# GpSimd's operand copies in five short-head attentions: one round per unit, begun after the unit's limits are split

### What does this kernel compute?

```python
# L2_attn: 16 heads of 16, causal; L3_attn: the same without the causal mask
scores = jnp.einsum('bqhd,bkhd->bhqk', q, k) * scale
attn = jax.nn.softmax(scores, axis=-1)
o = jnp.einsum('bhqk,bkhd->bqhd', attn, v).reshape(B, S, H)
...
# L0_xattn, L3_xattn: 32 heads of 8, keys and values from the context, q and k rotated by position
logits = jnp.einsum('bqhd,bkhd->bhqk', q, k) * scale
w = jax.nn.softmax(logits, axis=-1)
attn = jnp.einsum('bhqk,bkhd->bqhd', w, v)
```

### What does the change do?

GpSimd's program is cut into two pieces, `score_operands(u)` (`QR`, `K1`) and `exponent_operands(u)` (`Q1`), each for one unit. It makes score operands of units 0 and 1 and exponent operands of unit 0 at the start. Then, for each u, it waits until unit u's limits are split, and makes score operands of unit u+2 and exponent operands of unit u+1. The number of elements copied is the same; with heads of 8 elements `QR` is copied in two halves. No other engine's program changes.

```diff
-            for b in range(B):
+            spread_heads = within.rearrange("p (h o) -> p h o", o=1).broadcast_to([P, per_row, P])
+
+            def score_operands(u):
+                b, c0 = u // per_b, (u % per_b) * span
                 t = slice(b * P, (b + 1) * P)
-                if b >= 2:
-
-                    pool.wait_ge(s.exponents_ready.sem, s.exponents_ready.at(last_of(b - 2)))
-                nc.gpsimd.tensor_copy(QR[:, b % 2, :, :], QT[:, :, t])
-                for c in range(DC):
-                    ins = nc.gpsimd.tensor_tensor(K1[:, b % 2, c, :, :], ...)
-                    ins.then_inc(s.operands_ready.up(), 1)
-                for c in range(DC):
-                    ins = nc.gpsimd.tensor_tensor(Q1[:, b % 2, c, :, :], ...)
-                    ins.then_inc(s.masked_ready.up(), 1)
+                nc.gpsimd.tensor_copy(QR[:, b % 2, c0:c0 + span, :], QT[:, c0:c0 + span, t])
+                for c in range(c0, c0 + span):
+                    nc.gpsimd.tensor_tensor(K1[:, b % 2, c, :, :], KT[:, c:c + 1, t].broadcast_to([P, per_row, P]), spread_heads, ALU.mult
+                                            ).then_inc(s.operands_ready.up(), 1)
+
+            def exponent_operands(u):
+                b, c0 = u // per_b, (u % per_b) * span
+                t = slice(b * P, (b + 1) * P)
+                for c in range(c0, c0 + span):
+                    nc.gpsimd.tensor_tensor(Q1[:, b % 2, c, :, :], QT[:, c:c + 1, t].broadcast_to([P, per_row, P]), spread_heads, ALU.mult
+                                            ).then_inc(s.masked_ready.up(), 1)
+
+            score_operands(0)
+            score_operands(1)
+            exponent_operands(0)
+            for u in range(U - 1):
+
+                pool.wait_ge(s.limits_ready.sem, s.limits_ready.at(u))
+                if u + 2 < U:
+                    score_operands(u + 2)
+                exponent_operands(u + 1)
```

More of the change, by code:

```diff
@@ L726, in _ @@
             nc.gpsimd.memset(pieces[:, :, :], 0.0).then_inc(s.values_spread.up(), 1)
-            for b in range(B):
+            spread_heads = within.rearrange("p (h o) -> p h o", o=1).broadcast_to([P, per_row, P])
+            def score_operands(u):
+                b, c0 = u // per_b, (u % per_b) * span
                 t = slice(b * P, (b + 1) * P)
-                if b >= 2:
-                    pool.wait_ge(s.exponents_ready.sem, s.exponents_ready.at(last_of(b - 2)))
-                nc.gpsimd.tensor_copy(QR[:, b % 2, :, :], QT[:, :, t])
-                for c in range(DC):
-                    ins = nc.gpsimd.tensor_tensor(K1[:, b % 2, c, :, :], KT[:, c:c + 1, t].broadcast_to([P, per_row, P]),
-                                                  within.rearrange("p (h o) -> p h o", o=1).broadcast_to([P, per_row, P]), ALU.mult)
-                    ins.then_inc(s.operands_ready.up(), 1)
-                for c in range(DC):
-                    ins = nc.gpsimd.tensor_tensor(Q1[:, b % 2, c, :, :], QT[:, c:c + 1, t].broadcast_to([P, per_row, P]),
-                                                  within.rearrange("p (h o) -> p h o", o=1).broadcast_to([P, per_row, P]), ALU.mult)
-                    ins.then_inc(s.masked_ready.up(), 1)
+                nc.gpsimd.tensor_copy(QR[:, b % 2, c0:c0 + span, :], QT[:, c0:c0 + span, t])
[16 more added lines that the diff above has]
+                exponent_operands(u + 1)
         @block.tensor
```

### Where does the old version spend its time?

How to read it: one execution, slowest core, us unless ns; L and a number is a source line. 1 busy time by engine, 2 the same in 40 slices (tenths; PEclk the granted TensorE clock), 3 DMA queues, 4 the chain that set the end, 5 groups by cost and what they waited for, 6 DMA issues and landing times. The chain is left out here.

```text
span 1858.0 us, 30112 instructions
## 1 busy us (share of the span) xinstructions
PE 1552.8 (84%) x11018; PEld 1122.7 (60%) x11070; DVE 1343.7 (72%) x2274; ACT 826.8 (44%) x1288; POOL 452.8 (24%) x515
## 2 busy tenths in 40 slices
PE   6899999999799897377788678889998768889863
PEld 5678888888695565122366435587775345746631
DVE  3299999999685765699688574557676843658687
ACT  3366667776323453544334321433334312515544
POOL 2233334444151430255113102310000001324200
PEclk8999999999899898688988989999999999998985
DMA  4000000000000000000010011010001310010000
GB/s 154 25 27 20 28 28 28 28 28 15 12 1 11 4 2 15 29 0 0 4 48 2 30 54 63 2 38 9 12 25 31 112 62 32 2 61 2 2 1 23
DMA packets 18150, 49.83 MB, mean 27 GB/s; under 512 B 2035, under 2 KB 8436, under 8 KB 16886
## 3 DMA queue, kind: packets, MB, share of 16 engines
q1 hardware_dynamic: 18038, 48.31, 7.7%
HBM read 47.26 MB, written 1.05 MB: 26 GB/s over the span
## 5 line engine op out<-in xcount | busy, mean ns | idle before, releaser
L2236 DVE SCALAR_TENSOR_TENSOR arena<-psum,arena 128x1016 f32<-128x1016 f32 (+2 forms) x240 | 303.5, 1265 | 36.0 <-ACT arena L2173 30.3
L903 DVE TENSOR_REDUCE limits<-psum 128x4 f32<-128x512 f32 (+2 forms) x256 | 148.2, 620 | 84.2 <-PE psum L758 51.6
L2082 PE MATMUL psum<-ssm_XT_hi,ssm_split 128*128 128x512 f32 x640 | 195.2, 408 | 11.5 <-POOL ssm_split L2041 5.8
L871 ACT ACTIVATE PT<-psum 128x1024 f32<-128x1024 f32 x112 | 108.6, 1021 | 116.3 <-PE psum L789 116.3
L2082 PEld LDWEIGHTS psum<-ssm_XT_hi,ssm_split 128*128 128x128 f32 x640 | 116.5, 192 | 36.7 <-POOL ssm_split L2041 10.7
L2173 ACT ACTIVATE arena<-psum,arena 128x1024 f32<-128x1024 f32 x80 | 89.1, 1114 | 106.5 <-PE psum L2082 105.1
L758 PE MATMUL psum<-K,QR 32*128 32x256 f32 (+1 forms) x320 | 119.7, 453 | 8.1 <-DVE limits L903 5.5
L2040 POOL TENSOR_TENSOR ssm_split<-arena,const 128x256 fp32r<-128x256 f32 x80 | 58.4, 730 | 199.2 <-PE psum L2082 196.3
L2082 PE MATMUL psum<-ssm_XT_lo,ssm_split 128*128 128x512 f32 x320 | 101.0, 397 | 0.0
L427 PE MATMUL psum<-const 128*128 128x512 bf16 x240 | 76.0, 429 | 18.5 <-PEq L610 5.0
L2927 POOL TENSOR_TENSOR fed<-dtx,b_all 128x1024 f32<-128x1024 f32 x16 | 67.3, 4206 | 83.0 <-DVE state L3004 51.6
(11 more groups left out here) (484 smaller groups left out, 3725.9 us busy)
## 6 DMA issues: line engine op xcount, KB each, us to landing
expert_mask<-in_expert_masks SPq DMA_DIRECT2D x32, 256.0 KB, 2.9
arena<-in_ssm_in SPq DMA_DIRECT2D x16, 384.0 KB, 2.9
arena<-in_L_xattn SPq DMA_DIRECT2D x1, 5120.0 KB, 16.0
arena<-in_ssm_in SPq DMA_DIRECT2D x16, 256.0 KB, 3.0
arena<-in_L_ffn SPq DMA_DIRECT2D x1, 2592.0 KB, 9.2
arena<-in_L_xattn SPq DMA_DIRECT2D x2, 1280.0 KB, 9.5
arena<-in_L_ffn SPq DMA_DIRECT2D x1, 2176.0 KB, 9.1
ssm_gated<-in_ssm_z SPq DMA_DIRECT2D x4, 512.0 KB, 6.1
```

The lines of the kernel that those rows point to most:

```text
L871: nc.scalar.activation(PT[:, u % 2, 2 * k:2 * k + 2, :, :].rearrange("p r h q -> p (r h q)"), p.psum[:, (2 + 2 * k) * 512:(4 + 2 * k) * 51 ...
L903: ins = nc.vector.tensor_reduce(limits[:, u % 2, r, :, k], score_bank(r)[:, :].rearrange("p (h k) -> p h k", h=4)[:, :, lo:hi], AX.X, ALU. ...
L2082: ins = nc.tensor.matmul(bank[tile_bank(r, tile) + half][:, :], w_part(tile, kw, c), x_part(kx, c, slice(half * 512, (half + 1) * 512)), s ...
L2236: ins = nc.vector.scalar_tensor_tensor(out[:, :, ago:], product[:, :, :P - ago], tap, out[:, :, ago:], ALU.mult, ALU.add)
```

### What were the times without the change?

| | |
|---|---|
| time, median of 3 (lowest to highest) | 1857.29 us (1857.21 to 1857.7) |
| span of the profiled execution | 1858.0 us |
| busy: PE, DVE, ACT, POOL | 84%, 72%, 44%, 24% |
| DVE maxima of the five attentions, L903 | 256 instructions, 148.2 us |
| idle of DVE just before L903 | 84.2 us, of it 51.6 us until PE L758 (scores) |

### What did the forecast say?

The prediction took each attention unit to be bound by a chain of scores, VectorE's maxima, split, TensorE's turn and next scores. Gains of 11.2 us (heads of 8), 5.5 (L2_attn, L3_attn) and zero (L1_xattn) sum to 16.7: 1840.6 us, range 1834 to 1847.

### Did it help?

Change in run time: -1.7%.

The changed kernel takes 1826.12 us (1825.41 to 1827.58, 4 runs) against 1857.26 us: a ratio of 0.9832, 95% interval 0.9818 to 0.9846, so 31.1 us less. The prediction was 1840.6 us (1834 to 1847). The two profiled executions in the table differ by 34.5 us, 3.4 more than the medians.

The account below looks back on a forecast made before the run.

Parts of the forecast that it names:

- a split waits for GpSimd, and that maxima out of PSUM do not: In the attentions, VectorE's split is lengthened by GpSimd copies (0.96 against 0.18 us for its subtraction); maxima from PSUM are not.
- GpSimd's round fits between two splits and operands are never late: A unit's round of 2.3 to 2.8 us should end before the next split, operands coming about a unit ahead.
- a disturbed split with heads of 8 costs 0.80 us, 7 times in two sublayers: L0_xattn and L3_xattn: two units take 8.92 us with one disturbed, 8.12 free; 11.2 us gained in all.
- L2_attn and L3_attn gain TensorE's idle time before the turn: Heads of 16: TensorE's idle before the turn, 0.23 us in L2_attn and 0.55 in L3_attn, 7 times each: 5.5 us.
- L1_xattn gains nothing: Put at zero: splits shorten, but the weight preparation behind them meets GpSimd's whole round, and TensorE's reads bound that stage.
- the sum: Gains of the five attentions added: 16.7 us in all, giving 1840.6 us.

### Why the direction was right and the size was not

A split is VectorE's pair of small instructions, a cast and a subtraction, that divides a unit's limits (the negated row maxima) into two bf16 parts; TensorE then turns the parts over, the turn. The main cause of the 31.1 us is that this split no longer meets GpSimd's copies. 32 splits that took 0.70 to 2.06 us take 0.39 to 0.43. Put back onto the splits, with everything else as changed, GpSimd's round of copies brought the time to 1863.3 us; with most of the copies left out of the kernel before, in its old order, it fell to 1836.8 us. The rest is put down to TensorE's clock, which was at the lower of its two levels (1.2 and not 2.4 GHz, granted clock 0.50 and not 1.00) for less time; that share is an estimate, below.

- That a split waits for GpSimd, and that maxima out of PSUM do not: right. The wait is for the running GpSimd instruction to end, so a cast or subtraction of 0.18 us takes up to 1.06 us beside copies of 1.04 us. With GpSimd's round moved beside them the maxima took 147.9 us in all, 148.2 before. The Trainium skill, "SBUF — State Buffer", section "Who interferes with whom", says of the pair of ports that GpSimd shares with VectorE, where VectorE is in a two-port mode, that whoever issues first gets it "for the whole instruction; the other fully blocks". The ends of the cast and of GpSimd's copy measured here, 652.03 and 651.99 us, agree; in which mode the cast ran no run here shows.
- That GpSimd's round fits between two splits and operands are never late: right, 4.06 us from split to split with heads of 8 elements (L0_xattn and L3_xattn).
- That a disturbed split with heads of 8 costs 0.80 us, 7 times in two sublayers: right for the last five of each (in L3_xattn the eleven steps from the fifth split to the last took 48.63 us before and 44.62 after, so 0.80 for each long split), too little for the others. At each start the first split was 1.67 us too long and the third 1.16: 5.7 us in all where 3.2 were counted. The first split of L0_xattn before the change, 2.06 us in place of 0.39:

```profile
613.32 2.04 POOL L734 TENSOR_TENSOR K<-KT,const 128x512 fp32r<-128x512 f32 x2
613.33 1.06 DVE L920 CAST pieces<-limits 128x16 bf16<-128x16 f32 x1
614.43 0.96 DVE L921 TENSOR_TENSOR pieces<-limits,pieces 128x16 bf16<-128x16 f32 x1
```

- That L2_attn and L3_attn gain TensorE's idle time before the turn, 1.6 and 3.9 us for 7 disturbed splits each: about right for the splits alone, though in L2_attn only 6 were disturbed, as its first took 0.39 us already. In L2_attn, kernels of nearly equal clock, one with long splits and one with short, differ by 2.0 (100.33 and 98.33 us) and 2.4 us (103.47 and 101.12); in L3_attn, the kernel with the round put back onto the splits took 62.40 us and the changed one 58.81, both at 0.97: 3.6 us.
- That L1_xattn gains nothing, as its weight preparation would meet the whole round: wrong. It gained 3.9 us. VectorE's instruction comes first there and GpSimd waits: in the timeline of the changed kernel the preparation takes 0.95 us, where one beside GpSimd took 1.35 before, and GpSimd's QR copy 1.05 us instead of 0.40. But most of the 3.9 us is clock: this stage spent 22.7 us at the lower level before and 11.7 after, at a price of about 0.25 us for each (worked out in the next step), so some 2.8 us.

```profile
969.60 0.95 DVE L1497 TENSOR_SCALAR arena<-arena,weight_scale 128x1408 f32<-128x1408 f32 x1
969.75 1.05 POOL L732 CAST QR<-QT 128x256 fp32r<-128x256 f32 x1 [1.30 <-DVE pieces L933]
```

- The step that failed most is the sum: it has no term for the clock. With a granted clock of either 1.00 or 0.50, the time at the lower level is 2 x (1 - mean clock) x length. Over the five attentions it was 68 us before and 31 after. L2_attn with the same instructions took 101.12 us with 14.2 us of it and 98.33 with 5.9, so 0.34 us for each; L1_xattn, 84.65 us with 16.9 and 83.37 with 11.7, gives 0.25. An estimate from these two stages: 9 to 13 us of the 31 are clock, and 18 to 22 are the collisions, of which 16.7 were forecast. The rows by split point the same way: 13.7 us in the two sublayers with heads of 8 (twice 1.67 + 1.16 + 5 x 0.80), 2.0 to 2.4 in L2_attn and 3.6 in L3_attn are 19.3 to 19.7 us without L1_xattn. The price is rough, as the mean clocks have two decimals: in L2_attn's second unit alone a fall of 6.8 us cost 3.0, or 0.44 for each.
- Is the clock's share the change's own? Only in part, and its size is open. In L1_xattn the three profiled kernels with long splits (the kernel before, the same with filling matmuls on TensorE, and the changed one with the round put back onto the splits) all had 22.7 us at the lower level, the five without had 11.6 to 16.9. But in L2_attn the fall of the second unit came in three kernels without a collision in that stage, and did not come in the kernel before once TensorE had filling matmuls. With 8 more filling matmuls in L0_xattn, which made that stage 0.5 us longer (91.62 against 91.16), the changed kernel took 1833.6 us, in one run of four 1827.2. So about 7 us (1833.6 - 0.5 - 1826.1) came and went with no split any longer. Not all of them belong to the attentions: of 8.6 us between the two profiled executions, 4.1 lie in L1_xattn and L2_attn, 0.5 in L0_xattn, and the other 4.1 in stages outside the five, such as 1.5 between L0_xattn and L1_xattn (185.71 and 187.21 us).

### What carries over to other kernels?

In this kernel a small VectorE instruction with operands in SBUF cost what was left of the GpSimd instruction beside it. Where a profile shows that, put GpSimd's copies behind it, where VectorE reads PSUM, and price each collision by the GpSimd instruction's length, and the first units of a stage by their own rows. Where TensorE waits in the first units of a stage, read the granted clock of those units before and after, and give it a term and a wider range. Before the last few microseconds of a gain are put down to a change, shift the stages a little and measure again, and look at the stages that did not change too.

### What had not been expected of the hardware

- The same instructions of L2_attn take 98.33 or 101.1 us, with the same 1.21 us of idle time ahead of the turn, by whether the granted clock falls in the second unit. With 8 filling matmuls some 500 us earlier, which made their own stage 0.5 us longer, it fell in the profiled execution; why is open.
- 16 filling matmuls in the same place gave 1831.0 us, 2.6 us less than 8 did, though their own stage became 3.3 us longer.
- Behind a VectorE instruction of 0.95 us that began first, GpSimd's copy of 0.40 us took 1.05 us; VectorE lost nothing.
